# Sharing the spreading of the keys between VectorE and GpSimd in a two-layer vision transformer

**Trace summary.** How to read it: one execution, slowest core, us unless ns; L and a number is a source line. 1 busy time by engine, 2 the same in 40 slices (tenths; PEclk the granted TensorE clock), 3 DMA queues, 4 the chain that set the end, 5 groups by cost and what they waited for, 6 DMA issues and landing times. The chain is left out here.

```text
span 1256.2 us, 18526 instructions
## 1 busy us (share of the span) xinstructions
PE 904.1 (72%) x6454; PEld 644.4 (51%) x6455; DVE 702.6 (56%) x1563; ACT 436.1 (35%) x882; POOL 282.1 (22%) x448
## 2 busy tenths in 40 slices
PE   7776387489894699883898953980008999999960
PEld 5655256267673567662676743660004555556540
DVE  3777395966668864869665679637002322233314
ACT  1211144654545464446445345630002222222210
POOL 1344130011600103200106000121761222222220
PEclk9788598599897599986799876985558999999995
DMA  8331640000100000100000000008933111111106
GB/s 243 106 117 56 167 106 1 1 1 2 39 3 0 1 2 11 30 1 1 1 2 20 2 1 1 1 21 317 280 99 120 54 50 54 50 50 50 55 29 233
DMA packets 67005, 74.70 MB, mean 59 GB/s; under 512 B 9549, under 2 KB 59509, under 8 KB 66932
## 3 DMA queue, kind: packets, MB, share of 16 engines
q1 hardware_dynamic: 51388, 54.39, 14.8%
q0 software_dynamic: 5568, 11.73, 2.7%
q10 hardware_dynamic: 9982, 7.67, 2.1%
HBM read 47.42 MB, written 26.22 MB: 59 GB/s over the span
## 5 line engine op out<-in xcount | busy, mean ns | idle before, releaser
L959 POOL TENSOR_TENSOR t_var<-t_mv,eps 99x3 f32<-99x3 f32 x32 | 6.2, 194 | 566.6 <-DVE t_mv L732 566.0
L1135 PE MATMUL ps<-t_xt,attn_w 128*128 128x296 f32 x384 | 109.4, 438 | 6.6 <-DVE t_region L740 6.0
L1656 DVE COPY mht<-ps 128x512 f32<-128x512 f32 x52 | 35.8, 688 | 124.2 <-PE ps L1612 124.2
L1603 PE MATMUL ps<-ew,mxt 128*128 x208 | 105.0, 628 | 0.0
L1621 PE MATMUL ps<-ew,mht 128*128 x416 | 104.5, 395 | 0.0
L1640 ACT ACTIVATE mh<-ps 128x512 f32<-128x512 f32 x52 | 31.0, 597 | 197.7 <-PE ps L1603 197.7
L1135 PEld LDWEIGHTS ps<-t_xt,attn_w 128*128 128x128 f32 x384 | 76.1, 203 | 33.4 <-DVE t_region L740 7.0
L1571 POOL DMA_INDIRECT weighted_d<-mo,result_row x52 | 50.4, 970 | 174.2 <-issue 169.1
L1621 PEld LDWEIGHTS ps<-ew,mht 128*128 128x128 f32 x416 | 75.8, 192 | 14.8 <-issue 0.2
L1590 PE MATMUL ps<-ident,mx 128*128 128x128 f32 x104 | 20.3, 280 | 85.1 <-DMA mx<-xs_d 85.1
L1217 PE MATMUL ps<-t_v,t_pt 111*64 111x51 f32 (+3 forms) x1536 | 76.2, 214 | 0.6
(11 more groups left out here) (220 smaller groups left out, 1956.1 us busy)
## 6 DMA issues: line engine op xcount, KB each, us to landing
ew<-in_W SPq DMA_DIRECT2D x32, 512.0 KB, 6.2
x<-in_x SPq DMA_DIRECT2D x8, 864.0 KB, 4.6
xs_d<-filler SPq DMA_DIRECT2D x2, 3354.0 KB, 25.7
mx<-xs_d SPq DMA_DIRECT2D x52, 129.0 KB, 2.0
t_h_in<-tokens_d SPq DMA_DIRECT2D x8, 297.0 KB
base_d<-t_qf SPq DMA_DIRECT2D x8, 297.0 KB
xn<-base_d SPq DMA_DIRECT2D x1, 2376.0 KB
ew<-weighted_d ACTq DMA_DIRECT2D x8, 297.0 KB
```

Source lines behind the costliest of these rows:

```text
L1135: mm = t.matmul(c.ps[:, bank, 0:NT], w[:, which, i, P * f:P * f + P], c.xt[:, i, 0:NT], start=(i == 0), stop=(i == 1))
L1603: mm = t.matmul(c.ps[:, 1, :], c.xt[:, f, :], ew1[:, bass.ds(e, 1), f, :].rearrange("p o n -> p (o n)"), start=False, stop=(f == 1))
L1656: v.tensor_copy(c.ht[:, :], c.ps[:, 2, :]).then_inc(c.ht_ready, 1)
```

**Old kernel.**

| | before |
|---|---|
| median of 3 runs | 1256.32 us (1255.61 to 1256.99) |
| the profiled execution: time, span | 1258.29 us, 1256.2 us |
| TensorE matmuls busy | 904.1 us (72%) |
| VectorE busy | 702.6 us (56%) |
| ScalarE busy | 436.1 us (35%) |
| GpSimd busy | 282.1 us (22%) |

**Reference program.**

```python
q, k, v = proj(wq, bq), proj(wk, bk), proj(wv, bv)     # B x 16 heads x 37 x 16
q, k = _apply_rope(q, cos, sin), _apply_rope(k, cos, sin)   # first layer only
att = einsum('bhtd,bhsd->bhts', q, k) * (1.0 / sqrt(16))
att = softmax(where(causal, att, -1e10))               # second layer: + relative bias, no mask
y = einsum('bhts,bhsd->bhtd', att, v)
h = h + y.transpose(0, 2, 1, 3).reshape(B, T, C) @ wp + bp
```

**Change tried.** VectorE now makes the copies of the first two head positions and signals `keys`; GpSimd makes those of the other two, after its bias addition of the same stage, and signals a new semaphore `more_keys`. TensorE waits for both. The four order strings are replaced: those of VectorE, ScalarE and TensorE keep their lengths, and GpSimd's has 16 letters more, for its 16 new steps.

```diff
 ORDER = {
     "vector": (
-        "ababbbbbabbbaabaaaaabbbaaabbbaaabbaabbaabaaabaabbbabaaabaabbaabbaaabbababbbaaababaabbbbbbbabbbaaa"
...
+        "ababaaaaaaabbabbbbbbaaabbbaaabbbaabbaabbabaaababbbabaababbbbbbabbabaabababaababbbbaaaaaababbbaaa"
...
     "gpsimd": (
-        "abbbbbaabaaaababbbabbaabaabbabaaabbababaaabbaaabaabbabbbbaaabaaabbabababbaabbbbabbaababab"),
+        "abaaabbbabbaababbababaababaaabbbbbaabbaaababaabbaaabababaaabbbabbbabaabbabaabbaababaabaabbbbbaab"
+        "ababbaba"),
...
-        qk_mm=8, q0=4, rope_mm=4, rope_cos=4, rope_sin=4, rope_sum=4, q1=4, keys=2,
+        qk_mm=8, q0=4, rope_mm=4, rope_cos=4, rope_sin=4, rope_sum=4, q1=4, keys=2, more_keys=2,
...
         def spread_keys(c, it, l):
             yield
             wait(v, c, it, *(("rope_sum", 4) if l == 0 else ("q1", 4)))
-            for o in range(QH):
+            for o in range(QH // 2):
                 kd = v.tensor_scalar(c.kd[:, :, :, o, :].rearrange("p f i t -> p (f i) t"),
                                      c.rn[:, 2:4, :].rearrange("p f (i t) -> p (f i) t", i=NI),
                                      k.head_mask[:, o:o + 1], None, ALU.mult)
...
+        def spread_keys(c, it, l):
+            wait(g, c, it, *(("rope_sum", 4) if l == 0 else ("q1", 4)))
+            for o in range(QH // 2, QH):
+                kd = g.tensor_scalar(c.kd[:, :, :, o, :].rearrange("p f i t -> p (f i) t"),
+                                     c.rn[:, 2:4, :].rearrange("p f (i t) -> p (f i) t", i=NI),
+                                     k.head_mask[:, o:o + 1], None, ALU.mult)
+            kd.then_inc(c.sem["more_keys"], 1)
+
...
                 yield
                 add_bias(c, it, l)
+                yield
+                spread_keys(c, it, l)
                 return
...
                 wait(t, c, it, "keys", l + 1)
+                wait(t, c, it, "more_keys", l + 1)
```

More of the change, by code:

```diff
@@ L79 @@
     "vector": (
[L80 to L84, removed]
@@ L85 @@
-        "aabbbbab"),
+        "ababaaaaaaabbabbbbbbaaabbbaaabbbaabbaabbabaaababbbabaababbbbbbabbabaabababaababbbbaaaaaababbbaaa"
+        "bbbaaabbaabaababaaababbbabbabbbaabbbabbbaaaaaabbbaaabbbaaabbaabaababaaababbbabaaabaabbaababaabba"
+        "babbaaababaabbbbbbaaaaaaabaabbbaabbbabbbbaaabaababbbbabaaaabbaaababbbbbbaaabbbaaabbbaabbaabbabaa"
+        "ababbbabaaabababaabbaaabbababababaabaabbbbbbaabaabbbaaabbbaabbaabbaaaabaababbbbaaaaaabaaabbbbbbb"
+        "bbaaabbbaaabbbaabbabbababbbabaaababbabaaaaaababaabbabababababaaabbbbbbabbbbaaabbbaaabbaabbaababb"
@@ L86 @@
+        "baabaaba"),
     "gpsimd": (
-        "abbbbbaabaaaababbbabbaabaabbabaaabbababaaabbaaabaabbabbbbaaabaaabbabababbaabbbabbaababab"),
+        "abaaabbbabbaababbababaababaaabbbbbaabbaaababaabbaaabababaaabbbabbbabaabbabaabbaababaabaabbbbbaab"
+        "ababbaba"),
     "scalar": (
-        "ababaaaabbbbbbaabbabaabbbaaabbbaaabbaaababaaababaabbababaaabbabbbbaaaababbabbbbbaabbbaaabbbaaabb"
-        "baababbaabbabbbabbbaaaaaaabbaaabbbaabbbaaabbbaaabbaabababbbbaabaabbababbbaabaaaabbbbabababaaaaab"
@@ L91 @@
-        "abaabbaaabbbaaababababbaabaabbaababbabbbabbaabbbaabbbaaabbbaaabbaabababbbaababaaabaaaaabbabbbbaa"
-        "aaaabababbbabbbaaaababbbaababaabbbabbaaabaaabbaabbbbbbababaaabbbaaabbbaaabbbaabbababaaabbabbbbab"
-        "babbbaabaaaabbbbabaaababaabababbaabbbaaababaabaabbabaabb"),
-    "tensor": (
[L95 to L101, removed]
+        "abababbbaaabaabbaaabbbaaabbbaaabbbaabbababaaababbbbbbbaabbbaabaaaabbbbabbababaaaaabbabaababaabaa"
@@ new lines @@
+        "abbbaabbabaabababaabbabbabbbaaabbbaabbbaaaaaabbbaabbababaaaabbaabbaabbaaabbabbbbaaaabaabababbaba"
+        "babaaaaababbabbbabbbabbaaabaababbaabbbbbaabbbaaabbaaabbbaaabbbaabbababaaaabbabbaaabbaaabbabbbbaa"
+        "aabaabaabbbbbbaaabbbaaabbbaaababababbaabaaaabababbbbbbaabbaaabbbababbabbbaaabbaabababbbaabaabaaa"
+        "abaaabbabbbbaabbbaaabbabbbaabbabaabbbaaabbbaaabbaabababa"),
+    "tensor": (
+        "abababbabaabaaabbaabbabaabbabaabbbaaabbabaababbabaababbabaababbababbaaaababbbabaabbabbbbbabbaaba"
+        "abbbbabaabaabbaabbabaabaaabbbaabababaaabaababababaababbababbaababaabaabbbbabbbabababababbaabbaba"
+        "aabbbaabababaaabaababababaababbababbaaaaababbababbbbbaaaaababbabbaaaababaabaabaaabbbaaabbabaaabb"
+        "abaaabbabababbbabbabbabbbbabaabaaaabaabbaabbbbbbbaabababababababbbaaabbabaababbabaababbabaababba"
+        "babbaaabaaabbabbbababbaaabaabbabbaaaabaababbbbaabbaabbabbbaaabbabaababbabaaababaaabababbbbabaaba"
+        "aaabaaabababbbbbbbabbabaabbaababbbaaabbabababbbabbabbaababbabaababaabbbabaaaabbabbbaaaaaabaabbab"
+        "baaababbbbbbababbabababaaabbbaababbabaababbabaababbabaababaababa"),
```

**Outcome.** New time over old: 1.024, so slower.

The change took 1285.93 us (median of 4 runs, 1284.8 to 1290.5) where the kernel before took 1256.65 us (4 runs, 1255.61 to 1257.51): a ratio of 1.024, 95% interval 1.0221 to 1.0258, some 29 us. The profiled execution has a span of 1284.4 us against 1256.2.

The account below looks back on a forecast made before the run. The prediction took each of two contexts' dependent chains to bound the tower. Spreads ending 0.7 us sooner gave at most 11 us over 16, about a third counted, 4 us: 1252 us, range 1238 to 1270.

Parts of the forecast that it names:

- What bounds the stage: a dependent chain in two contexts, no engine full.: Attention tower: each context's dependent chain bounds it; of 165 us TensorE was busy 129.5, VectorE 116.2, GpSimd 27.8.
- One multiplication on GpSimd takes about 0.7 us, so the pair ends 0.7 us sooner than VectorE's four.: Spread: GpSimd's two multiplications by a column take 1.4 us instead of VectorE's 2.1, at most 11 us over 16.
- the forecast's 2.09: Spread on VectorE: four multiplications of 0.522 us each take 2.09 us, 33.4 us over 16 spreads.
- The alternative that it weighed: GpSimd's multiplications in the spread: at the addition's rate 592 elements take 1.40 us, 2.8 us a spread.
- Most of the spread is hidden, since TensorE was seen waiting for it only once, 3.2 us, so only a third of a shift shows.: TensorE's wait for the spread: most of its length already hidden, so about a third of 11 us counts, 4 us.
- Half of VectorE's multiplications, 16.7 us, leave it.: Spread on VectorE: half of its 33.4 us of multiplications, 16.7 us, moves off VectorE.
- The holding of one engine by the other: VectorE beside GpSimd: one multiplication took 2068 ns where 522 is usual, read as being held by GpSimd.
- The new orders may move as much either way.: Engines' order strings: the replaced orders may shift the time as much as the 4 us gain, either way, unpriced.
- The strongest way to the other side, 1268 us: Spread: GpSimd at the addition's rate ends 0.7 us later, 11 us over 16, about 1268 us; chance of slower 0.38.
- Its second half: GpSimd's queue: its multiplications delay the small normalisation steps queued behind them; no separate size given.

**Why the prediction was wrong.**

The main cause: GpSimd's two copies take 3.9 us (63.0 us over 16 spreads), where all four on VectorE, when nothing held them up, took 1.84 us, and TensorE's first score matmuls wait for them, 27.0 us in all. With all four copies back on VectorE, GpSimd busy for as long on small instructions that move next to nothing, and the scores waiting for it, the kernel was as slow, 1.0242 times the one before; with the sharing as in the change, but score matmuls that read only a copy of VectorE's (the scores of three of the four head positions left out) and so need not wait for GpSimd at first, it was back at 1.0009.

- *What bounds the stage: a dependent chain in two contexts, no engine full.* It held: the late release alone cost the whole loss, with no engine full. An extra of about 3.9 - 1.84 = 2.1 us in 16 links of the chain makes at most 34 us; some 29 us were lost.
- *One multiplication on GpSimd takes about 0.7 us, so the pair ends 0.7 us sooner than VectorE's four.* This step failed, and it decided the sign. It took the rate of GpSimd's copies (825 ns for 768 elements) for a multiplication by a column, because both read one tensor. Measured were 1977 ns in the mean and 1761 at the least. VectorE's four took 1.84 us and not the forecast's 2.09, since their records overlap; so GpSimd's pair ended not 0.7 us sooner but 2.1 us later. The alternative that it weighed, the 1811 ns of a sum of two tensors of 768 elements and so 1.40 us, was too low as well: the two-tensor form, tried in the place of the column form, took 1270 ns, but the form that the change uses is slower than either.
- *Most of the spread is hidden, since TensorE was seen waiting for it only once, 3.2 us, so only a third of a shift shows.* This step failed too: it took the profile's one named wait for all of them. In the kernel before TensorE stood 10.6 us ahead of the first scores, at six of the 16 spreads; the profile puts five of these waits down to "issue", but at all six the scores began 0.10 us after VectorE's last copy. And where nobody waited, the slack could be small: one such spread ended 0.8 us before its first score, and the spread at its place in the kernel after cost a wait of 3.20 us. So of some 34 us of added length most appeared, and the idle time ahead of the first scores grew from 10.6 to 27.0 us. With one copy on GpSimd instead of two it was 12.1 us, 10.3 of them for GpSimd, at a ratio of 1.0063. What a shorter spread would have brought, no run tested.
- *Half of VectorE's multiplications, 16.7 us, leave it.* They did, but the others grew from a median of 522 to 967 ns, and VectorE's busy time fell by 3.3 us only. The holding of one engine by the other was rightly read from the one record of 2068 ns: in that spread VectorE's four copies took 4.83 us beside two bias additions on GpSimd. In this change the held copies of VectorE were not what cost time: VectorE's half still ended ahead of GpSimd's, and with the same holds, but no first scores waiting for GpSimd, nothing was lost. GpSimd's pair was held up too, which is a part of its late end: two multiplications at the least time of 1761 ns would be 3.5 us, the mean pair took 3.9. Holding does cost where the held copies are the ones waited for: with all four on VectorE beside two unneeded ones on GpSimd, VectorE's took 17.6 us longer in all, TensorE stood 15.0 us ahead of the first scores against 6.1 us without GpSimd's copies, and the ratio was 1.0155. How much of that time is this wait alone was not taken apart.
- *The new orders may move as much either way.* They moved nothing: with all four copies on VectorE they took 1.0014 times the time before (0.9996 to 1.0031), and the sharing in the old orders cost the same 2.4%.
- *The strongest way to the other side, 1268 us:* the right mechanism for the late pair, sized at 0.7 us a spread where it is about 2.1. Its second half, normalisation steps delayed behind GpSimd's long instructions, was not what cost time: without TensorE's wait the same instructions in the same queue cost nothing.

How 16.4 us more of idle time ahead of the first scores become some 29 us was not taken apart. TensorE's matmuls were also busy for 5.9 us more (910.0 against 904.1 us, the same 6454 of them), at a granted clock of 0.831 instead of 0.839 over the span.

**What to carry to other kernels.**

Price work that moves to another engine by a row of the same instruction form on that engine; a copy there says little of a multiplication by a column. Where work is shared, the user waits for the slower half: compare that half with the whole on the old engine before counting what the old engine saves. And a producer for which the trace names no waiter may still have no slack, or be waited for under another name ("issue"); look in the timeline at how long before its first use it ends.

**What the runs showed of the hardware.**

GpSimd's multiplication of 128 x 592 fp32 elements by a column took 1761 ns at the least, the multiplication with a repeated mask tensor 1270 ns in the mean, so one input less was not quicker. The Trainium skill, page "GPSIMD Engine Reference", section "Engine selection", calls one-input operations on GpSimd roughly line-rate; for this instruction the measurement differs, as VectorE took 515 ns at the least for the same, and decides.

VectorE and GpSimd stretch each other. Four copies on VectorE, begun together with two on GpSimd, filled 2.75 us instead of 1.84 us, and GpSimd's pair 4.31 us, while a pair that ran mostly beside none of these copies took 3.73 us. Beside GpSimd's small instructions on 99 x 3 elements VectorE's four stayed at 1.83 to 1.87 us.

The Trainium skill, page "SBUF — State Buffer", section "SBUF: two separate sides", describes the pair of ports that the two engines share as an exclusive lock that the loser waits for through the whole instruction of the other. The trace agrees where GpSimd adds two tensors. The longest VectorE copy in the change, 2129 ns instead of some 515, is the first of the two here; it began 0.40 us after a bias addition on GpSimd and ended some 0.5 us after it:

```profile
695.70 2.04 POOL L973 TENSOR_TENSOR t_hb<-t_h_in,attn_ob 99x768 f32<-99x768 f32 x1
...
696.10 3.06 DVE L754 TENSOR_SCALAR t_region<-t_region,head_mask 128x592 f32<-128x592 f32 x2
```

It does not agree for GpSimd's multiplication by a column, and there the measurement decides: in one spread GpSimd began its first at 516.57 us, VectorE its two copies at 516.76, and VectorE was done with both at 518.08, 1.51 us after GpSimd's start, while no such multiplication took less than 1761 ns.
